# Attention of a two-layer stack rebuilt: projection transposed, mask on TensorE, maximum and norm inside the exponential, halves exchanged by DMA

### What does this kernel compute?

```python
def _layer(x, wqkv, qs, ksc, wo, ...):
    h = shift_token(x)                     # second half of the features comes from the token before
    q, k, v = jnp.split(h @ wqkv, 3, axis=-1)          # then split in heads
    q = l2norm(q) * qs                     # t / max(norm(t), 1e-12)
    k = l2norm(k) * ksc
    q, k = rotary_xpos(q, k)               # t * cos * scale + rotate_half(t) * sin * scale
    o = local_attention(q, k, v)           # softmax(8 q k^T, masked to 0 <= i - j <= 64) @ v
    x = x + o.transpose(0, 2, 1, 3).reshape(b, n, INNER) @ wo
    ...
```

### What was edited?

Both attention phases are written anew; the feed-forward parts, the experts and the recurrence keep their work.

- q and k are projected with features on partitions for four batch rows (512 tokens) at a time, so that no transposes of q and k are needed. v is still projected per row, with tokens on partitions.
- The rotation: VectorE multiplies the projection twice out of PSUM by tables; the second product is exchanged between halves of 32 partitions by four DMA transfers inside SBUF, and GpSimd adds it.
- The norms: ScalarE squares, TensorE sums with a selector matrix, ScalarE takes logarithm, exponential and square, VectorE does one Newton step. The norm of k is spread by TensorE and multiplied into k; the norm of q becomes the scale of the exponential.
- The mask is added by a bfloat16 product with the identity into the score bank. VectorE takes the negative maximum from PSUM; ScalarE takes the exponential per head straight from PSUM, with scale and bias per partition and the sum as accumulated output. GpSimd divides. The output product comes out with features on partitions, so that no transpose follows.
- PSUM: a ring of four banks for all projections and norms, two banks for the scores of one row, one for transposes, one for the output. All slots are unrolled.

The diff, cut to its core (the older lines stand above; `project`, the sums of squares, the norms and the Newton step are told in the list):

```diff
+        hh, hl = kit.sb("hh", [D, 2, 4, N], F32R), kit.sb("hl", [D, 2, 4, N], F32R)
+        qT, kT = kit.sb("qT", [128, 2, 4, 512]), kit.sb("kT", [128, 2, 4, 512])
+        vt = kit.sb("vt", [N, 2, 4, INNER])
+        sq = kit.sb("sq", [128, 8, 512])
+        ut, t2 = kit.sb("ut", [128, 3, 512]), kit.sb("t2", [128, 3, 512])
+        ssc, lns, r0, r0s, nw, rr = (kit.sb(n, [128, 512]) for n in ("ssc", "lns", "r0", "r0s", "nw", "rr"))
+        sc8 = kit.sb("sc8", [N, 2, 4, 2, 4])
+        nm, bias = kit.sb("nm", [N, 2, 2, 4]), kit.sb("bias", [N, 2, 2, 4])
+        sums, rinv = kit.sb("sums", [N, 2, 2, 4]), kit.sb("rinv", [N, 2, 2, 4])
+        pr = kit.sb("pr", [N, 2, 4, N])
+        prT = kit.sb("prT", [N, 2, 4, N])
+        oT = kit.sb("oT", [128, 2, 4, 2, N])
+        ring = [kit.ps(f"ring{i}", [128, 512]) for i in range(RING)]
+        p_s = [kit.ps(f"p_s{i}", [128, 512]) for i in range(2)]
+        p_t, p_o = kit.ps("p_t", [128, 512]), kit.ps("p_o", [128, 512])
...
+            def swap(w, g, c):
+                n = block_number(w, g, c)
+                sp.wait_ge(s_u, n + 1)
+                if n >= 3:
+                    sp.wait_ge(s_add, n - 2)
+                for lo, hi in ((0, 32), (32, 0), (64, 96), (96, 64)):
+                    sp.dma_start(t2[lo:lo + 32, n % 3, :], ut[hi:hi + 32, n % 3, :]).then_inc(s_swap[n % 3], 16)
...
+            def add(w, g, c):
...
+                n = block_number(w, g, c)
+                to = (kT if w == "k" else qT)[:, g % 2, c, :]
+                pool.wait_ge(s_rel, item[w, g, c] + 1)
+                pool.wait_ge(s_swap[n % 3], 64 * (n // 3 + 1))
+                pool.tensor_tensor(to, to, t2[:, n % 3, :], ALU.add).then_inc(s_add, 1)
+            def divide(b, j):
...
+                pool.wait_ge(s_rinv, half(b, j) + 1)
+                pool.tensor_tensor(pr[:, j, :, :], pr[:, j, :, :],
+                                   rinv[:, b % 2, j, :, None].to_broadcast([N, 4, N]), ALU.mult).then_inc(s_P, 1)
...
+            def claim(i):
+                if i >= RING:
+                    pe.wait_ge(s_rel, i - RING + 1)
+                return bank(i)
...
+            def scores(b):
...
+                g, u = divmod(b, 4)
+                if b >= 1:
+                    pe.wait_ge(s_exp, half(b, 0))
+                pe.wait_ge(s_rel, item["rk", g, 3] + 1)
+                pe.wait_ge(s_add, block_number("q", g, 3) + 1)
+                to = p_s
+                for j in range(2):
+                    pe.matmul(to[j][:, :], r.ident_h[:, :], r.mask4[:, :], start=True, stop=False, skip_group_check=True)
                 for c in range(4):
+                    for j in range(2):
+                        rows, toks = slice(64 * j, 64 * j + 64), slice(128 * u, 128 * u + 128)
+                        m = pe.matmul(to[j][:, 128 * c:128 * c + 128], qT[rows, g % 2, c, toks], kT[rows, g % 2, c, toks],
+                                      start=False, stop=True, skip_group_check=True)
+                m.then_inc(s_S, 1)
+            def transpose_p(b, j):
...
+                pe.wait_ge(s_P, half(b, j) + 1)
+                if half(b, j) >= 1:
+                    pe.wait_ge(s_prT, half(b, j))
                 for c in range(4):
+                    t = pe.transpose(p_t[:, 128 * c:128 * c + 128], pr[:, j, c, :], ident)
+                t.then_inc(s_T, 1)
+            def output(b):
...
+                g, u = divmod(b, 4)
+                pe.wait_ge(s_prT, half(b, 1) + 1)
+                pe.wait_ge(s_rel, item["v", g, u] + 1)
+                if b >= 1:
+                    pe.wait_ge(s_oT, b)
+                for c in range(4):
+                    for j in range(2):
+                        h = 2 * c + j
+                        m = pe.matmul(p_o[64 * j:64 * j + 64, 128 * c:128 * c + 128], vt[:, g % 2, u, DH * h:DH * h + DH],
+                                      prT[:, j, c, :], start=True, stop=True, skip_group_check=True)
+                m.then_inc(s_O, 1)
...
+            for s in range(-AFRONT, B + 3):
+                g, u = divmod(s, 4)
+                transpose_p(s - 1, 1)
+                if u == 3:
+                    out_project(s)
+                    project("k", g + 2, 0)
+                    scores(s + 1)
+                    project("k", g + 2, 1)
+                    output(s - 1)
+                    project("k", g + 2, 2)
+                    transpose_p(s, 0)
+                    project_v(g + 1, 1)
+                elif u == 0:
+                    project("k", g + 1, 3)
+                    scores(s + 1)
+                    project("q", g + 1, 0)
+                    output(s - 1)
+                    project("q", g + 1, 1)
+                    transpose_p(s, 0)
+                    project_v(g, 2)
+                elif u == 1:
+                    project("q", g + 1, 2)
+                    scores(s + 1)
+                    project("q", g + 1, 3)
+                    output(s - 1)
+                    square_sums(g + 1)
+                    transpose_p(s, 0)
+                    out_project(s)
+                    project_v(g, 3)
+                else:
+                    project_v(g + 1, 0)
+                    scores(s + 1)
+                    output(s - 1)
+                    q_norms(g + 1)
+                    k_norms(g + 1, 0)
+                    transpose_p(s, 0)
+                    for c in range(1, 4):
+                        k_norms(g + 1, c)
...
+            def exps(b, j):
...
+                g, u = divmod(b, 4)
+                act.wait_ge(s_bias, b + 1)
+                if b >= 1:
+                    act.wait_ge(s_T, half(b - 1, j) + 1)
+                for c in range(4):
+                    e = act.activation(pr[:, j, c, :], p_s[j][:, 128 * c:128 * c + 128], ACT.Exp,
+                                       scale=sc8[:, g % 2, u, j, c:c + 1], bias=bias[:, b % 2, j, c:c + 1],
+                                       accum_out=sums[:, b % 2, j, c:c + 1])
+                e.then_inc(s_exp, 1)
+            def copy_pT(b, j):
...
+                act.wait_ge(s_T, half(b, j) + 1)
+                if b >= 1:
+                    act.wait_ge(s_O, b)
+                act.activation(prT[:, j, :, :].rearrange("p c n -> p (c n)"), p_t[:, :], ACT.Copy).then_inc(s_prT, 1)
...
+            for s in range(-AFRONT, ASLOTS):
+                g, u = divmod(s, 4)
+                exps(s, 0)
+                copy_pT(s - 1, 1)
+                if u == 3:
+                    square("k", g + 2, 0)
+                    exps(s, 1)
+                    square("k", g + 2, 1)
+                    copy_oT(s - 1)
+                    copy_pT(s, 0)
+                    square("k", g + 2, 2)
+                elif u == 0:
+                    square("k", g + 1, 3)
+                    exps(s, 1)
+                    square("q", g + 1, 0)
+                    copy_oT(s - 1)
+                    copy_pT(s, 0)
+                    square("q", g + 1, 1)
+                elif u == 1:
+                    square("q", g + 1, 2)
+                    exps(s, 1)
+                    square("q", g + 1, 3)
+                    copy_oT(s - 1)
+                    copy_pT(s, 0)
+                else:
+                    first_norms(g + 1)
+                    exps(s, 1)
+                    copy_oT(s - 1)
+                    copy_pT(s, 0)
+                    high_part(g + 2)
         @block.vector
...
+            def rotate(w, g, c):
...
+                i, n = item[w, g, c], block_number(w, g, c)
+                dve.wait_ge(s_sq, n + 1)
+                if g >= 2:
+                    dve.wait_ge(s_S, 4 * (g - 1))
+                if n >= 3:
+                    dve.wait_ge(s_swap[n % 3], 64 * (n // 3))
+                t = 2 if w == "k" else 0
+                src = bank(i)[:, :].rearrange("p (b n) -> p b n", b=4)
+                to = (kT if w == "k" else qT)[:, g % 2, c, :].rearrange("p (b n) -> p b n", b=4)
+                dve.tensor_tensor(ut[:, n % 3, :].rearrange("p (b n) -> p b n", b=4), src,
+                                  tab[:, t + 1, None, :].to_broadcast([128, 4, N]), ALU.mult).then_inc(s_u, 1)
+                dve.tensor_tensor(to, src, tab[:, t, None, :].to_broadcast([128, 4, N]), ALU.mult).then_inc(s_rel, 1)
...
+            def maxima(b):
...
+                g, u = divmod(b, 4)
+                dve.wait_ge(s_S, b + 1)
+                if b >= 2:
+                    dve.wait_ge(s_exp, half(b - 2, 1) + 1)
+                for j in range(2):
+                    m = dve.tensor_reduce(nm[:, b % 2, j, :], p_s[j][:, :].rearrange("p (c n) -> p c n", c=4),
+                                          X, ALU.max, negate=True)
+                m.then_inc(s_nm, 1)
+                dve.wait_ge(s_nm, b + 1)
+                dve.wait_ge(s_rel, item["rq", g] + 1)
+                dve.tensor_tensor(bias[:, b % 2, :, :], nm[:, b % 2, :, :], sc8[:, g % 2, u, :, :], ALU.mult).then_inc(s_bias, 1)
+            def invert(b, j):
...
+                dve.wait_ge(s_exp, half(b, j) + 1)
```

(213 more changed lines are left out.)

479 lines of the change are left out of this document (151 added, 328 removed).

### What did one profiled run look like?

One profiled execution on the slowest core, in us unless ns is written; L12 is line 12 of the kernel. 1 busy time (PEld: TensorE's weight loads), 2 busy tenths in 40 slices (PEclk: granted clock), 3 DMA queues, 4 the chain that ended last, 5 costly groups with the idle time before them and its releaser, 6 DMA issues. The chain is left out here.

```text
span 1398.2 us, 20977 instructions
## 1 busy us (share of the span) xinstructions
PE 1057.3 (76%) x5553; PEld 804.5 (58%) x5553; DVE 981.5 (70%) x2969; ACT 634.4 (45%) x1105; POOL 889.2 (64%) x602
## 2 busy tenths in 40 slices
PE   7222209995566658999999987997899999987897
PEld 4000008995455547777777763555777777774554
DVE  6777406775444458999989972666999989993565
ACT  2222103442222227766766752325776767663332
POOL 1777763444777749899898960007988888990000
PEclk9555558997555559999999997998999999998899
DMA  9931117873222200000000000000000000000001
GB/s 269 267 105 50 52 46 197 247 247 114 53 51 53 53 16 1 1 0 0 0 0 0 0 1 0 0 0 1 1 1 0 0 0 0 0 1 0 8 23 30
DMA packets 82607, 66.08 MB, mean 47 GB/s; under 512 B 21394, under 2 KB 69756, under 8 KB 82556
## 3 DMA queue, kind: packets, MB, share of 16 engines
q1 hardware_dynamic: 74220, 48.49, 12.3%
q0 software_dynamic: 8192, 16.76, 4.4%
q10 hardware_dynamic: 144, 0.25, 0.1%
HBM read 33.84 MB, written 31.65 MB: 47 GB/s over the span
## 5 line engine op out<-in xcount | busy, mean ns | idle before, releaser
L957 POOL TENSOR_TENSOR at_rn<-at_ss,at_minus_half 128x16 f32<-128x16 f32 x64 | 242.3, 3786 | 57.2 <-DVE at_ss L1203 54.7
L288 POOL DMA_INDIRECT xbuf<-ds_x1tok,ds_dest x128 | 129.4, 1011 | 74.3 <-issue 40.3
L773 POOL DMA_INDIRECT rc_rows<-obuf,r_ix x128 | 123.9, 968 | 48.3 <-issue 38.7
L966 POOL TENSOR_TENSOR at_qn<-at_t 128x1024 f32<-128x1024 f32 x62 | 148.5, 2396 | 0.0
L1025 PE MATMUL at_p_s<-at_kT,at_qT 128*128 128x256 f32 x512 | 136.8, 390 | 7.6 <-ACT at_kT L1135 4.2
L970 POOL TENSOR_TENSOR at_qn<-at_qn,at_rn 128x1024 f32<-128x1024 f32 x62 | 135.9, 2193 | 8.9
L1042 PEld LDWEIGHTS at_p_o<-at_vaug,at_prT 128*128 128x128 f32 x1024 | 129.4, 192 | 14.0 <-ACT at_prT L1146 9.2
L1141 ACT ACTIVATE at_pr<-at_sm 128x512 f32<-128x512 f32 x128 | 80.7, 630 | 124.0 <-DVE at_sm L1239 123.0
L1042 PE MATMUL at_p_o<-at_vaug,at_prT 128*128 128x65 f32 x1024 | 129.9, 270 | 7.4 <-ACT at_prT L1146 4.1
L1232 DVE CUSTOM_DVE_ANT_0 at_sm<-at_p_s,r_mask 128x128 f32<-128x128 f32 x512 | 117.3, 283 | 22.6 <-issue 22.4
L1377 POOL TENSOR_TENSOR ff_rs<-ff_vs,ff_minus_half 128x4 f32<-128x4 f32 x16 | 16.1, 1008 | 147.2 <-DVE ff_vs L1496 147.2
(11 more groups left out here) (218 smaller groups left out, 2690.6 us busy)
## 6 DMA issues: line engine op xcount, KB each, us to landing
xbuf<-ds_zero SPq DMA_DIRECT2D x5, 2048.0 KB, 17.3
ex_xe<-xbuf SPq DMA_DIRECT2D x32, 320.0 KB, 3.2
obuf<-ex_oe SPq DMA_DIRECT2D x32, 320.0 KB, 2.3
ex_we<-in_L_ffn_w SPq DMA_DIRECT2D x96, 64.0 KB, 2.6
ds_xtok<-in_x SPq DMA_DIRECT2D x4, 512.0 KB, 6.3
xbuf<-ds_x1tok,ds_dest POOLq DMA_INDIRECT x128
r_xc<-in_x SPq DMA_DIRECT2D x4, 512.0 KB
rc_rows<-obuf,r_ix POOLq DMA_INDIRECT x128, 2.5
```

Source lines behind the costliest of these rows:

```text
L288: pool.indirect_dma_start(xbuf, bass.IndirectOffsetOnAxis(ap=dest[:, b, k:k + 1], axis=0), x1tok[:, b, :], None, bounds_check=SLOTS - 1, o ...
L773: pool.indirect_dma_start(rows[:, u, k, :], None, obuf, bass.IndirectOffsetOnAxis(ap=r.ix[:, c, k:k + 1], axis=0)).then_inc(s_g[u], 16)
L957: pool.tensor_tensor(rn[:, u, :], ss[:, u, :], minus_half[:, :], ALU.pow).then_inc(s_rn, 1)
L966: pool.tensor_tensor(qn[:, u, :], t1[:, u, :], t2[:, u, :], ALU.add).then_inc(s_add, 1)
```

### How long did it take before?

| | |
|---|---|
| time, median of 3 runs | 1398.29 us (1394.68 to 1402.15) |
| span of the profiled execution | 1398.2 us |
| TensorE busy (matmul) | 1057.3 us, 76% |
| VectorE busy | 981.5 us, 70% |
| GpSimd busy | 889.2 us, 64% |
| ScalarE busy | 634.4 us, 45% |
| mean granted TensorE clock | 0.852 of full speed |
| first attention, seen by its transposes of q and k | from 523.9 us |
| second attention, first and last work | about 944 to 1280 us |

### What was expected?

A loop between in-order TensorE and ScalarE was taken as the bound: (10.3 - 10) x 32 + 6 = 16 us per layer, about 32 in all, giving 1430 us, range 1335 to 1535; slower 0.57, faster 0.37.

### What happened to the run time?

The edit cost 18.5% of the run time.

The changed kernel takes 1657.66 us (median of four runs, 1652.77 to 1661.08) against 1399.6 us for the kernel before beside it: a ratio of 1.185, 95% interval 1.182 to 1.188, so 258 us slower. The direction was forecast, the size was not: 1657.66 us lies far outside 1335 to 1535 us.

The account below looks back on a forecast made before the run.

Parts of the forecast that it names:

- this loop: Attention rows: next scores wait for the row's last exponential, next exponentials for copies needing TensorE's later work; about 10.3 us.
- sums of work per row: New attention, per row: about 6.5 us on VectorE, 5 on GpSimd, 7 on ScalarE, 8 to 11 on TensorE.
- the loop's length: Attention row, from last exponential to last exponential: TensorE then ScalarE pieces sum to 9.9 us, with hand-offs about 10.3.
- TensorE's part: After a row's last exponential: scores 1.5 us, projection 0.8, output products 1.0, another projection 0.8, transposes 0.6.
- The four exponentials: ScalarE, each half of a row: four exponentials of 128 elements take 1.4 us, each between 288 and 596 ns.
- A copy and a square: ScalarE, ahead of each half's exponentials in a row: copy 0.6 us and square 0.6 us.
- ScalarE's part: Row's end on ScalarE: copy 0.6 us, square 0.6, four exponentials 1.4, then the same again.
- A term named and not counted: Attention slots with the output projection or the norms are longer, and some of it overlaps; no size given.
- The start: Beginning of each attention layer: sixteen rotary products before the first score add about 6 us per layer.

### Why was the prediction right in direction and wrong in size?

- **The main cause.** The change made a loop between in-order engines: with two score banks, a row's scores wait for the eight exponentials of the row before, and those exponentials stand behind copies of results that TensorE makes only after the scores of their own row. TensorE idles 193.5 us before the scores while no engine is busy for more than 69% of the span, and a row takes 13.5 us where it took 9.85. The fixed orders of the work close this loop: with the same instructions and the same two banks, but the scores moved behind the output products and first transposes on TensorE, the reciprocals moved ahead of the maxima on VectorE and the divisions ahead of most additions on GpSimd, the kernel took 1469.4 instead of 1657.7 us. That is 188 of the 258 us lost, what TensorE's clock regained included (0.80 to 0.88 in one stretch). With the orders left alone and four score banks (the ring for projections cut to two) it took 1483.3 us. Either opens the loop: the two banks do not force this loss, the order with them does, and no engine's work does. Both together were not tried.
- **What was right.** The prediction named this loop, its links and their order, found no engine's sum of work that forbids a gain, and forecast slower, though by 0.3 us per row and a longer start only. Its sums of work per row came out: it counted 8 to 11 us on TensorE, 6.5 on VectorE, 7 on ScalarE and 5 on GpSimd, and in the second layer they are busy for 10.0, 6.2, 6.6 and 4.5 us per row. With one exponential of 512 elements in place of four of 128 the kernel took 1511.4 us, 146 less: ScalarE's time was in the loop.
- **The step that failed: the loop's length.** The prediction added the loop up to 10.3 us for a plain row, one without output projection or norms; in the trace a plain row takes 12.15 us. TensorE's part was put at 4.7 us and takes 6.5 (1284.3 to 1290.8). Every duration was read in the kernel before where the granted clock was 1.00, and a lower clock was put at nothing; the new kernel is granted 0.79 in the same phase. The sizes at full clock were right: in the kernel with all three orders moved the same five parts, at a granted clock of 1.00, take 4.72 us (lines below, in order: scores, projection, output products, projection, transposes; the second number is the length, the last but two the granted clock). So what failed in TensorE's part is the clock that was taken for granted. A wait of 3.2 us on average (193.5 us in 60 of them) precedes the scores, and around the plain row from 1284.33 to 1296.48 us the granted clock is 0.54 in the products behind its scores and 0.50 in the next scores. Within two rows of this trace two mask products take 1.03 us or 0.60, the sixteen records of the scores 2.08 us or 1.31, output products 1.79 us or 1.09. With eight useless products of 512 columns put into each such wait the clock rose from 0.80 to 0.93 in one stretch and the kernel took 1573.2 us, 84 less. The Trainium skill ("TensorE: Matmul & The Clock Gate", Part 1) tells of a gate with two levels, 1.2 and 2.4 GHz, set by how busy TensorE has been; the granted clocks of 0.50 and 1.00 here agree.

```profile
1096.85:1098.25 1.40, 1.40 (x17) 0.97 (x17) 0.00 (x0) 1.18 (x3) 1.04 (x1) 1.00 0.48 114
1098.25:1099.05 0.80, 0.80 (x5) 0.67 (x4) 0.68 (x2) 0.00 (x0) 0.00 (x0) 1.00 0.39 95
1103.26:1104.29 1.03, 1.03 (x17) 0.86 (x17) 1.03 (x3) 1.03 (x4) 0.32 (x1) 1.00 0.49 119
1104.29:1105.09 0.80, 0.80 (x6) 0.51 (x4) 0.78 (x2) 0.80 (x5) 0.72 (x1) 1.00 0.34 82
1105.09:1105.78 0.69, 0.64 (x6) 0.55 (x6) 0.18 (x1) 0.69 (x3) 0.40 (x1) 1.00 0.39 95
```

- **The four exponentials** were put at 1.4 us and take 1.74 and 1.9: starts lie 0.43 to 0.44 us apart. Each comes with a read of its sum (221 ns in the profile); what the read alone costs was not tried. A copy and a square ahead of them, put at 1.2 us, take 0.97, so ScalarE's part is 5.6 us and not 5.2.
- **A term named and not counted.** The prediction said that slots with the output projection or the norms are longer and that some of it overlaps, and gave it nothing. Plain rows take about 12.1 us, others up to 18.1 (17.68 from 1254.59 to 1272.27 us), the last three of a layer 8.0 to 10.5, and the mean is 13.53. That is 1.4 us per row, or 88 us; the plain row's 12.15 in place of 10.3 us is 118 us.
- **The start** was put at 6 us per layer more and is 10.8 in the second layer, 10 us in all. With 10 us more because the old row took 9.85 us and not 10, these terms make 226 of the 228 us between the forecast of 1430 and 1657.7 us.
- **The exchange by DMA** was not a cause: without it the kernel took 1648.9 us, 9 us less. It became one only when other links were moved: with the orders of TensorE and VectorE changed and GpSimd's not, the division waited behind an addition that waited for the exchange, and the time was 1646.1 us.
- **What is left** in the kernel with all three orders moved, 1469.4 against 1398.0 us, is (10.6 - 9.85) x 64 = 48 us of longer rows (its 32 rows of the second layer start between 1009.8 and 1338.4 us) and a longer start, 979.3 to 1009.8 us there, 12.4 us more than before in that layer. The longer rows are not the plain ones: these take mostly 8.0 to 9.0 us, less than the old 9.85. Rows with sums of squares and an output projection take 10.9 us, and those with the norms about 16 us, as the one from 1080.93 to 1096.85 us. In it TensorE waits 4.04 us (the line below) for the Newton step, which VectorE does behind the next maxima. What moving the norms would bring was not tried.

```profile
1087.06 1.09 PE L1104 MATMUL at_ring<-r_cst,at_rr 128*128 128x128 f32 x4 [4.04 <-DVE at_rr L1349]
```

### What carries over to other kernels?

Where buffers are few and engines follow fixed orders, write down the loop from one use of a buffer to the next through every queue, sum it with all that stands ahead of each link, also for the longer slots, and compare it with the fullest engine; sums of busy time do not give the time when the loop is longer. If one link is moved and the time stays, look at which wait took the place of the old one. Here the gain came only with the third step: the order of TensorE (with the first reciprocals) brought 23 us, with that of the other reciprocals 12 in all, and with GpSimd's 188; other subsets were not tried. Where the loop leaves TensorE waiting, as here, ask what it costs at the lower clock: the same parts took 6.5 us in place of 4.7.

### What did the runs show of the hardware that was not expected?

- Eight useless products of 512 columns before each row's scores, in TensorE's wait, made the kernel 84 us faster: the granted clock rose from 0.80 to 0.93 in the same stretch.
- An exponential of 128 elements with a summed output takes 472 ns and a read of 221 ns, in part overlapped; four take 1.74 us from start to end, and the one of 512 without scale, bias and sum per head that replaced them took 0.59 us.
- Four transfers of 64 KB inside SBUF, issued one behind the other, took 5.4 us in one hand-over from the end of the product to the start of the addition that waits for them (with the orders of TensorE and VectorE moved), while the profile gives 2.0 us, by the median, for one to land. The Trainium skill ("DMA: Bandwidth & Descriptors", "Anatomy of one DMA") gives a fixed cost of about 2.0 us, there for transfers that GpSimd issues; the single transfers here, which SyncE issues, come out alike.
